# Matmuls of zeros in TensorE's waits, in an eight-core transformer tower

## The edit

A tile of zeros is set once by GpSimd, and a helper multiplies 128 of its columns by 256 into a bank of PSUM that is not in use. 5 to 10 such matmuls stand ahead of every norm's transposes; in attention 3 there are 110 ahead of the output projection and 30 ahead of the second norm's transposes, in attention 1 5 and 2 within the stage, in attention 0 8 more ahead of the values, and in the last MoE 16 ahead of the wait for the gate's weights.

```diff
--- before.py
+++ after.py
@@ -81,6 +81,7 @@
         self.carrier = self.sb("carrier", [128, 1])
+        self.zeros = self.sb("zeros", [128, 256])
         self.iota = self.sb("iota", [128, TT, E])
@@ -161,6 +162,12 @@
+def fill(nc, mem, bank, n):
+
+    for _ in range(n):
+        nc.tensor.matmul(bank[:, 0:256], mem.zeros[:, 0:128], mem.zeros[:], start=True, stop=True)
+
+
 def open_sems(nc, ctx, stage, names):
@@ -188,7 +195,7 @@
         tokens = sb("tokens", [128, 512])
-        S = open_sems(nc, ctx, "tok", ("x_first", "x_second", "edge", "fold_psum", "folded",
+        S = open_sems(nc, ctx, "tok", ("x_first", "x_second", "edge", "zeroed", "fold_psum", "folded",
                                        "tokens_psum", "tokens_ready", "turned"))
@@ -231,6 +238,7 @@
         def _(pool):
+            nc.gpsimd.memset(mem.zeros[:], 0.0).then_inc(S["zeroed"], 1)
             nc.gpsimd.memset(mem.halves[:], -0.5)
@@ -276,6 +284,8 @@
             pe.wait_ge(S["folded"], 2)
+            pe.wait_ge(S["zeroed"], 1)
+            fill(nc, mem, mem.bank[5], 5)
             for s in range(2):
@@ -530,6 +540,7 @@
             pe.wait_ge(mem.loaded[stage], 16)
+            fill(nc, mem, mem.bank[0], 10)
             turn_pairs(nc, pe, mem.xn, mem, S, T)
@@ -825,6 +838,7 @@
                 experts(j)
+            fill(nc, mem, CT, 16)
             pe.wait_ge(S["weights_ready"], 1)
@@ -928,6 +942,7 @@
             pe.wait_ge(mem.loaded[stage], 16)
+            fill(nc, mem, PT[0], 10)
             turn_pairs(nc, pe, mem.xn, mem, S, T)
@@ -1109,6 +1124,7 @@
             pe.wait_ge(mem.loaded[stage], 16)
+            fill(nc, mem, UP[1], 6)
             turn_pairs(nc, pe, xn, mem, S, T)
@@ -1135,6 +1151,7 @@
             last.then_inc(S["num_psum"], 1)
+            fill(nc, mem, UP[1], 5)
             pe.wait_ge(S["num_ready"], 2)
@@ -1146,6 +1163,7 @@
             last.then_inc(S["merged"], 1)
+            fill(nc, mem, UP[1], 2)
             for r in range(2):
@@ -1447,6 +1465,7 @@
             pe.wait_ge(mem.loaded[stage], 16)
+            fill(nc, mem, SB[0], 6)
             for half in range(2):
@@ -1507,6 +1526,7 @@
+            fill(nc, mem, SB[0], 8)
             pe.wait_ge(S["xs_ready"], 1)
@@ -1736,6 +1756,8 @@
             for r in range(2):
+                if r == 0:
+                    fill(nc, mem, UP[3], 10)
                 pe.wait_ge(S["xn_ready"], r + 1)
@@ -1744,12 +1766,14 @@
                 nc.tensor.matmul(bank, w(name), ht[:], start=True, stop=True).then_inc(S["kvr"], 1)
+            fill(nc, mem, UP[3], 110)
             pe.wait_ge(S["sy_ready"], 2)
             last.then_inc(S["x1_psum"], 1)
+            fill(nc, mem, UP[3], 30)
             pe.wait_ge(S["xn_ready"], 4)
```

## The program it belongs to

```python
h = _L0_tok_ref(x, W)                        # rfft of patches, times W
h = h + attn0(_layernorm(h)); h = h + moe0(_layernorm(h))    # windowed attention; top 2 of 8
h = h + attn1(_layernorm(h)); h = h + moe1(_layernorm(h))    # linear attention; top 2 of 8
h = h + attn2(_layernorm(h)); h = h + moe2(_layernorm(h))    # full softmax; top 2 of 8
h = h + attn3(_layernorm(h)); h = h + moe3(_layernorm(h))

def attn3(x):
    h = _ln(x, g1, b1)
    k, v, sr = h @ Wk, h @ Wv, sigmoid(h @ Wr)
    y = _wkv(decay / T, first / T, k, v)     # a scan over the tokens for each channel
    x = x + sr * y @ Wo
    h2 = _ln(x, g2, b2)
    return x + sigmoid(h2 @ Wr_ffn) * (square(relu(h2 @ Wk_ffn)) @ Wv_ffn)

def moe3(xf):                                # one expert per token
    H = gelu(xf @ W1 + b1)
    probs = softmax(H @ Wg + bg)
    return sum_e where(argmax(probs) == e, probs[:, e] * (H @ Wd[e] + bd[e]), 0)
```

## Where the time went without the edit

| what | before |
|---|---|
| median of 3 runs | 407.73 us (407.25 to 412.2) |
| the profiled execution, its time | 406.8 us |
| its span, slowest core | 405.0 us |
| PE / DVE / ACT / POOL busy | 284.0 / 189.4 / 119.9 / 59.9 us |
| mean granted TensorE clock, cores | 0.751 to 0.764 |

### Profiler output for the unedited kernel

How to read it: one execution, slowest core, us unless ns; L and a number is a source line. 1 busy time by engine, 2 the same in 40 slices (tenths; PEclk the granted TensorE clock), 3 DMA queues, 4 the chain that set the end, 5 groups by cost and what they waited for, 6 DMA issues and landing times. The chain is left out here.

```text
span 405.0 us, 4178 instructions; the slowest of 8 cores (403.4 to 405.0 us)
## 1 busy us (share of the span) xinstructions
PE 284.0 (70%) x1430; PEld 167.8 (41%) x1430; DVE 189.4 (47%) x611; ACT 119.9 (30%) x207; POOL 59.9 (15%) x63
## 2 busy tenths in 40 slices
PE   1939969784966661999958899499994501556990
PEld 1615968673424440432232478343243101343630
DVE  0165289704464437401452355430326797441565
ACT  1013146521404010476301445167530310205000
POOL 9122014613004014000010000200003000201000
PEclk9965669855695655699995799779997655566696
DMA  8991000000000000000000000000000000000001
GB/s 176 327 331 55 2 0 1 2 0 0 2 1 0 2 0 1 0 2 0 0 1 2 0 2 0 1 2 0 0 2 0 1 0 0 0 2 0 0 1 26
DMA packets 4868, 9.50 MB, mean 23 GB/s; under 512 B 1008, under 2 KB 3824, under 8 KB 4592
## 3 DMA queue, kind: packets, MB, share of 16 engines
q1 hardware_dynamic: 3488, 8.13, 6.5%
q10 hardware_dynamic: 1360, 1.11, 1.3%
HBM read 8.98 MB, written 0.26 MB: 23 GB/s over the span
## 5 line engine op out<-in xcount | busy, mean ns | idle before, releaser
L153 POOL TENSOR_TENSOR rs<-ve,halves 128x4 f32<-128x4 f32 x22 | 24.1, 1097 | 232.2 <-DVE ve L140 232.2
L437 PE MATMUL banks<-moe_xt,img_moe 64*128 64x512 f32 x152 | 49.9, 766 | 2.4 <-DVE moe_xt L330 1.5
L637 ACT ACTIVATE moe_hid<-banks,img_moe 128x1024 f32<-128x1024 f32 x32 | 35.0, 1113 | 25.9 <-PE banks L437 25.2
L315 PE MATMUL banks<-ident,xn 128*128 128x128 f32 x24 | 8.1, 440 | 35.7 <-DVE xn L145 35.7
L680 PE MATMUL banks<-moe_hid,img_moe 128*64 128x512 f32 x128 | 31.0, 605 | 0.0
L437 PEld LDWEIGHTS banks<-moe_xt,img_moe 64*128 64x128 f32 x152 | 15.0, 228 | 27.6 <-ACT moe_hid L637 15.7
L606 DVE SCALAR_TENSOR_TENSOR moe_wy<-banks,img_moe,moe_cwb 128x1024 f32<-128x1024 f32 x6 | 7.7, 1284 | 33.1 <-PE banks L680 33.1
L315 PEld LDWEIGHTS banks<-ident,xn 128*128 128x128 f32 x24 | 3.5, 203 | 39.0 <-issue 34.7
L1360 DVE SCALAR_TENSOR_TENSOR attn_p<-attn_e,attn_ws,attn_p 128x384 f32<-128x384 f32 x24 | 16.9, 703 | 0.7
L821 PE MATMUL banks<-img_moe,moe_hid 128*128 128x512 f32 x32 | 16.3, 662 | 0.0
L680 PEld LDWEIGHTS banks<-moe_hid,img_moe 128*64 128x64 f32 x128 | 7.8, 136 | 19.9 <-issue 18.2
(11 more groups left out here) (272 smaller groups left out, 537.3 us busy)
## 6 DMA issues: line engine op xcount, KB each, us to landing
img_moe<-image_moe SPq DMA_DIRECT2D x2, 1582.0 KB, 20.2
img_moe<-image_moe SPq DMA_DIRECT2D x1, 937.0 KB, 24.6
img_moe<-image_moe SPq DMA_DIRECT2D x1, 710.0 KB, 12.8
raw<-x ACTq DMA_DIRECT2D x2, 256.0 KB, 8.6
raw<-x SPq DMA_DIRECT2D x2, 256.0 KB, 9.1
img_attn<-image_attn SPq DMA_DIRECT2D x1, 451.0 KB, 22.9
img_attn<-image_attn SPq DMA_DIRECT2D x1, 433.5 KB, 11.3
img_attn<-image_attn SPq DMA_DIRECT2D x1, 385.0 KB, 13.4
```

Source lines behind the costliest of these rows:

```text
L153: nc.gpsimd.tensor_tensor(part(mem.rs, g), part(mem.ve, g), part(mem.halves, g), ALU.pow).then_inc(sems["rstd_ready"], 1)
L315: last = nc.tensor.transpose(banks[k // 2][:, 128 * (k % 2):128 * (k % 2) + 128], tokens[:, 2 * k:2 * k + 2, :].rearrange("p a c -> p (a c ...
L437: last = nc.tensor.matmul(banks[:, 512 * r:512 * r + 512], w1[rows_of(r), 128 * chunk:128 * chunk + 128], xt[rows_of(r), 0:512], start=Tru ...
L637: nc.scalar.activation(hid[:, n % RING], HB[n % 2][:], ACT.Relu if relu else ACT.Gelu, bias=b1[:, chunk:chunk + 1]).then_inc(S["hid_ready" ...
```

## A guess before measuring

DVE and GpSimd were taken to set the pace, with TensorE waiting at a clock of 0.50. Overruns of 35 us in attention 3 and 6.8 us in the last MoE, less 27.5 us of clock gain, gave about +14 us: 422 us, range 410 to 434.

## Measured

Slower: a run takes 8.1% more time than it did.

The kernel after took 441.81 us (median of 4 runs, 441.27 to 442.85) against 407.87 us before (median of 4, 407.25 to 412.2): ratio 1.0812, 95% interval 1.0717 to 1.0907. It is slower by 34 us. Executions in which the cores of one die (0 to 3, or 4 to 7) ran at a lower granted clock than the other's and took longer are left out of the ratios and of the times of the experiments. The profiled execution took 441.27 us and its slowest core, core 2, spans 439.5 us.

What follows compares the result with a forecast made beforehand.

Steps and rivals of the forecast that it cites:

- The price of a fill: Every group of fills: one fill, half as wide as a 128x512 matmul, takes 0.85 us at 0.50 and 0.43 us at 1.00.
- The strongest case against: All fills: at 0.11 us each, 110 fit the wait, nothing overruns, about 385 us; faster by over 2% was given 0.10.
- The delay in attention 3: Attention 3: the 110 fills start attn_sy's matmul 28 us late, the 30 the second transposes 6.6 us late: +35 us.
- projections that end earlier: Attention 3, first half: its projections, at the higher clock behind the norm, save 3 to 4 us.
- the 16 fills: Last MoE: they stand behind four experts with no idle time after them and add 6.8 us.
- the gain of the clock: Matmuls on the path behind the norms, halved by running at 2.4 instead of 1.2 GHz: 27 to 28 us saved in all.
- the clock's part in the last MoE: Last MoE: the higher clock behind its norm saves 5 us, apart from what the 16 fills cost.
- the wait was 3.3 us, not 4.3: Ahead of the norms' transposes: ten fills take 4.3 us at 1.00, about what a norm leaves behind its stage's barrier.
- an overrun of 2 us: MoEs 0 to 2, where the clock was already down: ten fills overrun by about 2 us; 2 us gained there together.

## Looking back

### Why the prediction was right in direction and wrong in size

The forecast was 422 us, range 410 to 434, and the kernel took 441.8 us. That it would be slower was right, and so was the reason; the size was off by 20 us.

**The main cause of the slower time** is that TensorE takes its queue in order and three groups of fills (matmuls of zeros) were longer than the waits they stood in. The 110 in the scans of attention 3 ran for 47.65 us ahead of an output projection whose input was complete 27.6 us before it began; the 30 in the second norm for 13.22 us, 6.9 us beyond the norm; the 16 in the last MoE for 7.07 us between matmuls that had no wait between them. The 110 alone, put into the kernel before, made 407.4 to 412.5 us into 440.3 to 440.9 us (ratio 1.0748). Cut to 44 and 13 the first two groups gave back 33 us (441.8 to 408.9 us), the 16 taken out as well gave 9 us by the times and 6.9 us by the trace (399.5 us; one execution each), and with the three groups left out and only the short ones kept the kernel took 399.1 us, 2.5% less than before (interval 1.8 to 3.2%).

**The price of a fill was right.** It was forecast at 0.43 us from 128x512 matmuls at the half clock; it is 0.433 us. The strongest case against, that a fill takes 0.11 us and 110 fit in the wait, fell with it. That case was given 385 us; by the prediction's own terms it is 380 us (407.7 - 27.5).

**The delay in attention 3 was right.** The output projection was forecast 28 us late and the second transposes another 6.6 us, less 3.5 us for projections that end earlier, together +31.1 us for that stretch; it became 31.6 us longer. For the 16 fills 6.8 us were forecast, 7.07 us measured.

**The step that failed is the gain of the clock, put at 27.5 us.** About 7 us of it arrived on the slowest core: its span is 34.5 us longer, and the overruns of the three groups are 27.6, 6.9 and 7.1 us. On the fastest core, with the same three overruns, about 22 us of it arrived (its span, 424.9 us, is 19.9 us longer than the 405.0 us of the slowest before). The granted clock did rise, from a mean of 0.75 to 0.89 on the slowest core, but four things were left out:

- *It falls again within the stages.* For attention 1 -6 us were forecast. From its first transposes to its last matmul only 3.0 us came (25.6 us for 28.6 us): its last matmuls took 3.68 us, as before, at 0.50. Then no matmul ran for 5.2 us, the ten fills ahead of MoE 1 began at half the clock, and the way from the last matmul to MoE 1's transposes became 3.9 us longer, +0.9 us in all. For the second half of attention 3 -4 us were forecast and +3.3 us came. For the clock's part in the last MoE it was -5 us, and instead the gate's scores became 1.0 us longer (5.28 to 6.30 us) and the first four experts 0.6 us.
- *Ten fills do not fit where the clock is down, and the wait was 3.3 us, not 4.3.* The forecast had an overrun of 2 us, for MoEs alone. The timeline after, core 2, ahead of MoE 1:

```profile
154.36 7.55 PE L168 MATMUL banks<-zeros 128*128 128x256 f32 x20 [5.16 <-PEq L177]
157.28 0.42 DVE L146 TENSOR_TENSOR xn<-xc,rs 128x256 f32<-128x256 f32 x1
158.34 0.42 DVE L146 TENSOR_TENSOR xn<-xc,rs 128x256 f32<-128x256 f32 x1 [0.64 <-POOL rs L154]
161.75 0.60 PE L325 MATMUL banks<-ident,xn 128*128 128x128 f32 x4
```

  The halves of the norm were done at 157.7 and 158.8 us and the transposes waited for the fills until 161.75 us, 3 to 4 us. With five fills for ten ahead of MoE 0 and MoE 1, in the kernel with its long groups cut (44, 13 and none for 110, 30 and 16), the three stages from MoE 0's transposes to attention 2's took 2.7 us less in the mean (108.8 for 111.5 us), though the stages then began at the half clock.
- *Eight fills in attention 0 stood where there was no wait.* Their input was there at 32.9 us, they ran from 33.73 us, and the matmuls behind them began at 39.16 us. For this attention -3 us were forecast and 0.0 us came. What these eight cost in the end is open, as the clock behind them was up and no run leaves them out.
- *The time is that of the slowest of eight cores, and after the change they differ by where the fall lands.* The forecast followed one clean course. Core 0 came near it: it spans 424.9 us, which with the 1.8 us that the time is above the span of the slowest core would be 427 us, within the range. Core 2 spans 439.5 us. In the second half of attention 3 the clock fell half a microsecond into the down projection on core 2 (6.67 us) and after it on core 0 (3.79 us). With four more fills in the pauses of that stage, in the kernel with its long groups cut, the down projection took 3.79 us on all eight cores, the stage at most 17.5 us instead of 21.4 us, the slowest core 392.2 us instead of 397.7 us, and the kernel 394 us instead of 399.5 us.

By this case's rows the moment of the fall is not tied to an instruction. The Trainium skill says as much (TensorE: Matmul & The Clock Gate, "What's actually happening"): the window by which the gate decides is free-running, "it doesn't reset when your kernel starts". By that rule, the trace agrees: same program, same pause of 1.5 us, and the fall comes within the down projection on some cores and behind it on others.

One reading of the prediction was a little off and changes nothing: before the change the clock of attention 3 was back at 320.0 us, 4.0 us after the three projections began at 315.99 us, not 4.5 us.

### What to carry to other kernels

Work put into a wait must be shorter than the wait at the clock that will be granted there: count its time from a row of the same form, and count the wait from the barrier or the last matmul to the input's last write, not from the row's idle time. Between matmuls with no idle time there is no wait to fill, and 16 fills there cost their full 7 us. Where a clock depends on pauses, short pauses within a stage matter beside the long one ahead of it (four fills took 4 us off the longest course of one stage), and on several cores the gain is to be read on the slowest, not on the one in the page.

### What the runs showed that was not expected

A third level of the granted clock. With the 110 fills alone, in the kernel before, the profile has it in the last MoE, on core 4 (a window: stretch, length, PE busy (instructions), granted clock, DMA share, GB/s):

```profile
420.00:425.00 5.00, 5.00 (x11) 0.81 0.00 0
```

The last six expert matmuls took 6.59 us on all eight cores, 5.42 us before and after: 1.2 times as long. The fills themselves, 47.65 to 48.06 us without a pause on every core at once, ran at 1.00 but for the first microsecond on two cores. But the level is not a matter of those fills: in the same execution cores 0 to 3 had it in seven stretches between 20 and 181 us, ahead of the first fill. In the kernel with five fills for ten ahead of MoE 0 and MoE 1 cores 0 and 1 had it between 17 and 176 us, and cores 2 and 3 of the same die did not; the window is of core 0, then of core 2:

```profile
100.00:105.00 5.00, 4.84 (x19) 0.81 0.00 0
100.00:105.00 5.00, 4.23 (x24) 1.00 0.01 2
```

With 44 and 13 fills it was cores 4 and 5 alone, between 16 and 175 us, and there fills ran at it too: six took 3.41 us on core 5, 2.83 us on cores at 1.00. In the profiled executions of the kernels before and after no such stretch is seen, so it does not enter the 34 us.

The Trainium skill (TensorE: Matmul & The Clock Gate, "Seeing it yourself") describes a peak-current limit that takes a whole die to 13/16 of its clock once three of its cores run dense matmuls, and says that all-zero operands don't trip it. 13/16 is 0.81, the level that the traces show, and 47.65 us of zeros on every core did not bring it. The whole die does not agree: two cores of a die had the level while the other two ran at 1.00, and the measurement decides. What brings the level on in one execution and not in another, no run here tells.
